# A first and a last group of one sequence, a new order of the pieces around them, and another queue for late weights

## The chip, the cores and the metric

The kernel runs on one core of a Trainium2 chip. What counts is the device time of one execution, in microseconds; of the unchanged kernel three executions were timed. Engines are named as in the profile: PE is TensorE (PEld its weight loads, PEclk the share of its clock that was granted), DVE VectorE, ACT ScalarE, POOL GpSimd, SP SyncE; SP and ACT also issue the transfers (DMAs).

## What is computed

Four layers, one behind the other, on x of 32 sequences x 256 tokens x 256 channels, each with a residual sum and conditioned by one vector per sequence:

```python
x = x + gate * mamba(layernorm(x) * (1 + scale) + shift)[perm]       # layer 0, tokens permuted
x = x + out(silu(film(layernorm(softmax_attention(layernorm(x))))))  # 16 heads of 16
x = x + gate * mamba(layernorm(x) * (1 + scale) + shift)             # layer 2
x = x + out(silu(film(layernorm(linear_attention(layernorm(x))))))   # softmax of q over d, of k over tokens
```

The core of a Mamba layer is a recurrence over the 256 tokens, for 512 channels and 16 states each:

```python
def step(h, inp):                      # h: 512 x 16 per sequence
    dt, B, C, u = inp
    h = h * exp(dt * A) + (dt * u) * B
    return h, sum(h * C, over states)
y = (ys + u * D) * silu(z);  out = y @ W_out
```

before it u, z come from a projection, u through a causal convolution of 4 taps and a silu, and dt, B, C from a projection of u.

## The kernel before

Work is cut into 16 groups of GB = 2 sequences (512 tokens). For each group and Mamba layer there is one *scan* of STEPS = 32 steps: four chunks of 128 channels by eight pairs of states. A step takes two states at once, 2 x 512 columns:

- SP brings the rows of B and C for the two states from bc_scratch in DRAM, broadcast over the partitions (`slice_in`, L1299), into rings of 3 (bs) and 2 (cs) buffers.
- ACT makes exp(dt * A), two activations (L1177), into a ring of 3 (da).
- DVE multiplies dt * u (in PSUM, dxp) by bs into z (L1227), then runs the hardware scan over da and z into hw, a ring of 4 (L1241).
- POOL multiplies hw by cs (L1259) and adds the two states (L1266).
- PE adds the 128x512 result into the chunk's sum in PSUM (L1128); at a chunk's end DVE multiplies that by silu(z) (L1210, `gated`).

Around a scan lie *pieces*: `front0`/`front1` (norm, projection and convolution of a Mamba layer; on DVE L1080), `mid` (projection of B, C and dt, up to dt * u of the first chunk; ends with the scratch write of B and C), `rest` (dt of the other chunks and silu(z), during the scan), `back` (W_out, gate, residual; L1343 on PE, L1381 and L1389 on DVE), `attn_a` and `attn_b` (softmax attention of the group's two sequences; its reductions are L1603, its head products L1510 and L1526, its normalization L1615 and L1617) and `lin_a` and `lin_b` (linear attention). Digits 0 and 1 stand for the first and the second Mamba layer. Pieces run on two lanes with their own buffers: lane A has fronts, back0 and the softmax attentions, lane B mid, rest, back1 and the linear attentions.

Everything is unrolled. PLAN (L527 to L539) lists the *stages*: in each one scan, and the pieces of lane A and B beside it. In the middle, even(i) holds scan (0, i) with attn_b, front1 of group i-1 and rest, back1, lin_a, mid1; odd(i) holds scan (1, i-1) with back0, attn_a of group i, front0 of i+1 and rest, lin_b, mid0. Scans alternate between layers, so 32 scans make 32 stages. The first two and last two stages are special: the second holds both attentions of group 0, and front1 and mid1, for scan (1, 0) can't start before them; the last but one likewise holds both attentions of group 15. The order of each engine's instructions within a stage comes from the table PLACES: each bit of a piece has a place counted in scan steps, and `segment` (L1844) emits whatever has the lowest place. An engine then runs its list in that order and waits on semaphores:

```python
streams = [scan] + [lane_pieces(eng, e, k, lane) for lane in range(2)]
while min(places) < END:
    which = places.index(min(places))
    places[which] = next(streams[which], END)
```

In the *prologue* SP issues the loads of the modulation weights (L1875), all other weights in two parts (L1891), then the writes of taps, bias rows and masks to scratch memory (L1895 to L1902), from which they are read back. PE forms the modulation of all 32 sequences in five products k = 0 to 4 (L1981) in three PSUM banks; DVE waits for the mask writes (L2041), clears the tile mb, then adds the biases to each product (L2048), by which the bank is freed, and builds the coefficients (L2063). After that all engines start on the stages.

Of the kernel before, what the change touches and what calls it, by code (L numbers as in the profile page):

```python
# [103 lines left out]

def front_piece(sem, name):
# [57 lines left out]
def linattn_piece(sem):  # L163
# [35 lines left out]
PLACES = {  # L199
    "first": {  # L200
        "front0": {
            "pe": [4.8, 6.8, 15.633, 15.967, 22.55, 22.8, 23.05, 31.633, 31.967],
            "act": [0.075, 2.7, 6.767, 8.767, 21.6, 23.3, 23.8, 29.433, 29.6, 29.767, 29.933],
            "dve": [1.665, 2.165, 23.665, 25.11, 25.22, 31.497, 31.663, 31.83, 32.163],
            "pool": [2.8, 29.3],
            "sp": [-41.2, -21.6],
        },
        "rest0": {
            "pe": [-66.667, -33.333, 2.767, 3.033, 5.633, 5.967, 9.9, 16.8],
            "act": [0.025, 0.05, 2.3, 2.5, 2.9, 6.433, 8.433, 12.6, 29.267],  # L210
            "dve": [1.165, 10.665, 14.665, 31.997],
            "pool": [2.3, 11.3, 22.217, 22.383],
            "sp": [-80.4, -60.8],
        },
    },
    "second": {
        "attn_a": {
# [17 lines left out]
            "act": [21.35, 21.6, 21.85, 24.35, 24.6, 26.35, 26.6, 26.85, 28.129, 28.157, 28.186, 28.214,  # L235
                    28.243, 28.271, 28.3, 28.329, 28.357, 28.386, 28.414, 28.443, 28.471, 28.5, 28.529,
# [295 lines left out]
for _i in range(2, NG - 1):  # L532
    PLAN += [even(_i), odd(_i)]
# [1605 lines left out]
```

## Time and profile before

| | us |
|---|---|
| three executions: median | 5254.92 |
| lowest, highest | 5250.87, 5263.99 |
| the profiled execution: its time | 5271.6 |
| its span in the profile | 5269.9 |
| first multiply of the first scan | 99.5 |
| from 5172, behind the last scan, to the end | 97.9 |

The profile is of one execution, and all its times count from the start of its span. I cut the span at the first multiply (L1227) of each scan; what lies between two cuts is one stage. A stage that is as long as an engine's work in it is bound by that engine; in one with an idle DVE something else is waited for.

### The profile page before, as it was taken

How to read it: one execution, taken by the hardware profiler on the slowest of the kernel's cores; microseconds unless marked ns; L12 is line 12 of the kernel's file. 1: busy time of each engine (PE TensorE's matmuls, PEld its weight loads, DVE VectorE, ACT ScalarE, POOL GpSimd, SP SyncE). 2: the span in 40 equal slices, each digit the busy share in tenths (PEclk: the TensorE clock that was granted, in tenths of full speed). 3: DMA queues.
4: the chain of work that ended last, by engine and by line, in shares of the span. 5: the costliest groups of instructions: out<-in, count | busy, mean ns of one | idle time of the engine just before them, and what ended most of it. 6: DMA issues, size and time to landing. Idle time of an engine off the chain costs nothing.

```text
span 5269.9 us, 54869 instructions
## 1 busy us (share of the span) xinstructions
PE 4424.5 (84%) x16792; PEld 2410.3 (46%) x16792; DVE 4659.3 (88%) x4552; ACT 3297.2 (63%) x5598; POOL 4054.6 (77%) x2840
## 2 busy tenths in 40 slices
PE   5688888888888888988888898888889888888765
PEld 2344445444444544444454454444444444444433
DVE  3885899989999998999999999999999999897573
ACT  3455576666766666676766666666667676665352
POOL 2864887878888787888878788887878788786472
PEclk8778899989999998998989999999999899898777
DMA  5753676667767676776767677676766667675361
GB/s 192 241 193 127 228 250 219 240 220 244 244 232 245 221 241 219 244 245 222 247 215 244 225 249 241 226 254 211 245 235 240 231 235 258 206 242 182 106 227 55
DMA packets 355050, 1164.53 MB, mean 221 GB/s; under 512 B 39347, under 2 KB 79330, under 8 KB 354758
## 3 DMA queue, kind: packets, MB, share of 16 engines
q1 hardware_dynamic: 309388, 1105.98, 61.4%
q10 hardware_dynamic: 45370, 55.04, 3.3%
q8 instruction: 135, 2.21, 0.2%
q14 instruction: 157, 1.29, 0.1%
HBM read 1140.78 MB, written 20.10 MB: 220 GB/s over the span
## 4 chain that ended last, share of the span: by engine, by line
DVE 44%; PE 28%; issue 14%; ACT 7%; DMA 3%; POOL 3%; ACTq 0%; DVEq 0%; POOLq 0%; SPq 0%
DVE hw L1241 23%; DVE ps L1227 11%; PE ps L1483 4%; PE ps L1128 4%; PE ps L900 4%; PE ps L1343 2%; ACT da L1177 2%; PE ps L909 2%; DMA bs<-bc_scratch 2%; PE ps L1510 2%; DVE mx L1603 2%; ACT L776 2%; POOL hw L1259 2%; DVE stats L826 1%; PE ps L1426 1%
## 5 line engine op out<-in xcount | busy, mean ns | idle before, releaser
L1259 POOL TENSOR_TENSOR hw<-hw,cs 128x1024 f32<-128x1024 f32 x1024 | 2414.2, 2358 | 519.4 <-DVE hw L1241 474.5
L1241 DVE TENSOR_TENSOR_SCAN hw<-da,ps 128x1024 f32<-128x1024 f32 x1024 | 2335.4, 2281 | 27.0 <-PE ps L1128 5.5
L1177 ACT ACTIVATE da<-dt,a_neg 128x510 f32<-128x510 f32 x2048 | 1331.0, 711 | 236.4 <-DVE hw L1241 233.9
L1266 POOL TENSOR_TENSOR hw<-hw 128x512 f32<-128x512 f32 x1024 | 1298.5, 1268 | 69.6
L1227 DVE TENSOR_TENSOR ps<-ps,bs 128x1024 f32<-128x1024 f32 x1024 | 1257.0, 1228 | 68.5 <-DMA bs<-bc_scratch 34.3
L1128 PE MATMUL ps<-hw,ident 128*128 128x512 f32 x2048 | 1150.8, 665 | 64.6 <-POOL hw L1266 64.2
L1128 PEld LDWEIGHTS ps<-hw,ident 128*128 128x128 f32 x2048 | 399.7, 211 | 477.3 <-issue 306.3
L900 PE MATMUL ps<-hT,w_in 128*128 128x512 f32 x1024 | 525.2, 644 | 92.0 <-DVE dt L1088 56.5
L1578 ACT ACTIVATE pts<-ps 128x512 f32<-128x512 f32 x512 | 278.6, 592 | 348.7 <-PE ps L1510 348.7
L776 ACT ACT_TABLE_LOAD x345 | 442.6, 1283 | 6.1
L1483 PE MATMUL ps<-k,q 32*128 32x256 f32 x2048 | 353.1, 470 | 93.9 <-DVE mx L1603 80.9
L1603 DVE TENSOR_REDUCE mx<-ps 128x2 f32<-128x512 f32 x512 | 331.5, 682 | 94.9 <-PE ps L1483 94.6
L900 PEld LDWEIGHTS ps<-hT,w_in 128*128 128x128 f32 x1024 | 195.1, 201 | 369.7 <-issue 205.5
L1483 PEld LDWEIGHTS ps<-k,q 32*128 32x128 f32 x2048 | 207.5, 218 | 303.3 <-DVE mx L1603 244.7
L1510 PE MATMUL ps<-q,k 32*128 32x256 f32 x2048 | 308.6, 421 | 30.1 <-ACT pts L1578 27.3
L1526 PE MATMUL ps<-pts,va 128*32 128x256 f32 x2048 | 285.4, 402 | 5.3 <-ACT pts L1578 4.9
L1111 POOL TENSOR_TENSOR dtx<-dt,u 128x512 f32<-128x512 f32 x128 | 162.5, 1270 | 164.8 <-DVE dt L1088 164.8
L1510 PEld LDWEIGHTS ps<-q,k 32*128 32x128 f32 x2048 | 184.8, 195 | 173.3 <-ACT pts L1578 118.1
L915 PE MATMUL ps<-xd,w_dt 97*128 97x512 f32 x256 | 160.8, 713 | 106.7 <-POOL dtx L1111 71.4
L1343 PE MATMUL ps<-w_out,dtx 128*128 128x256 f32 x1024 | 231.9, 382 | 5.9 <-DVE x_c L1389 3.4
L909 PE MATMUL ps<-u,taps 128*128 128x512 f32 (+3 forms) x512 | 230.4, 593 | 0.0
L1343 PEld LDWEIGHTS ps<-w_out,dtx 128*128 128x128 f32 x1024 | 196.2, 192 | 55.8 <-issue 27.0
(180 smaller groups left out, 5283.1 us busy)
## 6 DMA issues: line engine op xcount, KB each, us to landing
bs<-bc_scratch SPq DMA_DIRECT2D x1024, 512.0 KB, 4.9
cs<-bc_scratch SPq DMA_DIRECT2D x1024, 512.0 KB, 3.7
taps<-taps_scratch SPq DMA_DIRECT2D x32, 512.0 KB, 7.0
xhat<-in_x ACTq DMA_DIRECT2D x16, 512.0 KB, 4.0
gate<-gates_scratch ACTq DMA_DIRECT2D x64, 128.0 KB, 5.8
x_b<-in_x ACTq DMA_DIRECT2D x16, 512.0 KB, 10.3
x_scratch<-x_b ACTq DMA_DIRECT2D x16, 512.0 KB, 3.4
x_c<-x_scratch ACTq DMA_DIRECT2D x16, 512.0 KB, 6.2
```

The costliest lines, as they stand in the source:

```text
L776: nc.scalar.preload_act_table_set(name)
L900: ins = nc.tensor.matmul(side[pc.bank[f"m{m}"]], w_in[l][:, k, m * P:(m + 1) * P], hT[:, k, :], start=(k == 0), stop=(k == DC - 1))
L1128: nc.tensor.matmul(yps, ident[:, :], hw[q % RING][:, 0, :], start=False, stop=(q % PER == PER - 1))\
L1177: ins = nc.scalar.activation(da[q % (AHEAD + 1)][:, k, :, 1:S], dt_[:, c, :].rearrange("p (b s) -> p b s", b=GB)[:, :, 1:S], ACT.Exp, scal ...
L1227: nc.vector.tensor_tensor(z, dxp.unsqueeze(1).broadcast_to([P, 2, T]), bs[s % B_RING][:, :, :], ALU.mult)\
L1241: nc.vector.tensor_tensor_scan(tile[:, :, :].rearrange("p n t -> p (n t)"), da[s % (AHEAD + 1)][:, :, :, :].rearrange("p n b s -> p (n b s)"),
L1259: nc.gpsimd.tensor_tensor(tile[:, :, :], tile[:, :, :], cs[s % C_RING][:, :, :], ALU.mult)\
L1266: nc.gpsimd.tensor_tensor(tile[:, 0, :], tile[:, 0, :], tile[:, 1, :], ALU.add)\
L1343: ins = nc.tensor.matmul(side[pc.bank[key]][:, k * D:(k + 1) * D], dtx[l][:, c, r * P:(r + 1) * P], w_out[l][:, c, :], start=(c == 0), sto ...
L1483: ins = nc.tensor.matmul(banks[hh][:, t * S:(t + 1) * S], q4[rr, h // 4, t * P:(t + 1) * P], k4[rr, h // 4, :], start=True, stop=True)
L1510: ins = nc.tensor.matmul(banks[hh][:, t * S:(t + 1) * S], k4[rr, h // 4, t * P:(t + 1) * P], q4[rr, h // 4, :], start=True, stop=True)
L1603: nc.vector.tensor_reduce(mx[:, :, h // 4, at0], side[pc.bank[f"s{p}{hh}"]].rearrange("p (t s) -> p t s", t=RB), X, ALU.max, negate=True). ...
```

## The change

SIZES makes 17 groups: one of a single sequence, fifteen of two, one of a single sequence. A group of one sequence has everything at half width (`wide(g)` columns instead of 512), its steps too: 2 x 256 columns. There are 34 scans: 30 of full width, and four of half width, which are (0, 0), (1, 0), (0, 16) and (1, 16).

PLAN is new at both ends. The scans start (0, 0), (0, 1), (1, 0), (0, 2) and go on as before; they end (0, 16), (1, 15), (1, 16). Two scans of the same layer can now follow each other, so what hung on alternation (dtx, bc_scratch) goes by the parity of the scan's turn (`slot`), and no stage is flushed any more before the next begins. At the end two linear attentions run at the same time: lin2_a on lane A, with the attention's buffers (`LinBuffers`, `on_a`) and PSUM banks 0 to 2, and lin_b on lane B. The x of the last group stays in x_b, without the trip through x_scratch.

In the prologue the second part of the weights (14 loads) is issued from ACT's queue; SP goes straight on to the scratch writes. DVE's wait for the masks, and the memset of mb behind it, come after the coefficients.

```diff
-NG = B // GB
+SIZES = [1] + [GB] * ((B - 2) // GB) + [1]
+NG = len(SIZES)
+SEQ = [sum(SIZES[:g]) for g in range(NG)]
...
-PLAN = [odd(-1),
-        step((0, 0), [("front0", 1)], [("rest0", 0)], "first"),
-        step((0, 1), [("back0", 0), ("attn_a", 0), ("attn_b", 0), ("front1", 0)],
-             [("mid0", 1), ("rest0", 1), ("mid1", 0)], "second"),
-        odd(1)]
-for _i in range(2, NG - 1):
+LAST = NG - 1
+PLAN = [step(None, [("front0", 0)], [("mid0", 0)], "before"),
+        step((0, 0), [("front0", 1)], [("rest0", 0), ("mid0", 1)], "first"),
+        step((0, 1), [("back0", 0), ("attn_a", 0), ("front1", 0)], [("rest0", 1), ("mid1", 0)], "second"),
+        step((1, 0), [("back0", 1), ("front0", 2)], [("rest1", 0), ("mid0", 2)], "third"),
+        step((0, 2), [("attn_a", 1), ("attn_b", 1), ("front1", 1)],
+             [("rest0", 2), ("back1", 0), ("lin_a", 0), ("mid1", 1)], "fourth"),
+        odd(2)]
+for _i in range(3, LAST):
     PLAN += [even(_i), odd(_i)]
-PLAN += [even(NG - 1),
-         step((1, NG - 2), [("back0", NG - 1), ("attn_a", NG - 1), ("attn_b", NG - 1), ("front1", NG - 1)],
-              [("rest1", NG - 2), ("lin_b", NG - 3)], "last_but_one"),
-         step((1, NG - 1), [], [("back1", NG - 2), ("mid1", NG - 1), ("rest1", NG - 1), ("lin_a", NG - 2),
-                                ("lin_b", NG - 2)], "last"),
-         step(None, [], [("back1", NG - 1), ("lin_a", NG - 1), ("lin_b", NG - 1)], "end")]
+PLAN += [step((0, LAST), [("attn_b", LAST - 1), ("front1", LAST - 1)],
+              [("rest0", LAST), ("back1", LAST - 2), ("mid1", LAST - 1)], "last_but_two"),
+         step((1, LAST - 1), [("back0", LAST), ("attn_a", LAST), ("front1", LAST)],
+              [("rest1", LAST - 1), ("lin_a", LAST - 2), ("lin_b", LAST - 2), ("mid1", LAST)], "last_but_one"),
+         step((1, LAST), [("back1", LAST - 1), ("lin2_a", LAST - 1)], [("rest1", LAST)], "last"),
+         step(None, [("back1", LAST), ("lin2_a", LAST)], [("lin_b", LAST - 1)], "end")]
...
-            follows = scan_now is not None and scan_then is not None and scan_now[0] != scan_then[0]
+            follows = scan_now is not None and scan_then is not None
...
+def slot(l, g):
+    return ORDER.index((l, g)) % 2
...
-            for part in range(2):
-                for dst, src in loads[part]:
-                    sp.dma_start(dst, src).then_inc(loaded[part], 16)
-                total_loads.append(16 * len(loads[part]))
+            for dst, src in loads[0]:
+                sp.dma_start(dst, src).then_inc(loaded[0], 16)
+            total_loads.append(16 * len(loads[0]))
+            later.extend(loads[1])
+            total_loads.append(16 * len(later))
...
+            for dst, src in later:
+                act.dma_start(dst, src).then_inc(loaded[1], 16)
             act.wait_ge(p_dve, DVE_READY)
...
-            dve.wait_ge(masks_out, 48)
-            nc.vector.memset(mb[:, :].bitcast(F32), 0.0)
             nc.vector.memset(small[:, :], 0.0)
+            nc.vector.memset(small_a[:, :], 0.0)
...
+            dve.wait_ge(masks_out, 48)
+            nc.vector.memset(mb[:, :].bitcast(F32), 0.0)
             for k in range(AHEAD + 1):
```

What this moves in three places, as the lists of instructions show it. First, SP's queue in the prologue, from the last load that stays on it. Before:

```order
L1891 DMA w_dt<-in_b_dt 1x512
L1891 DMA w_out<-in_w_out 128x4x256 x2
L1891 DMA w_a_q<-in_w_a_q 128x2x512
L1891 DMA w_a_k<-in_w_a_k 128x2x512
L1891 DMA w_a_v<-in_w_a_v 128x2x256
L1891 DMA w_a_out<-in_w_a_out 128x2x256
L1891 DMA w_l_q<-in_w_l_q 128x2x256
L1891 DMA w_l_k<-in_w_l_k 128x2x256
L1891 DMA w_l_v<-in_w_l_v 128x2x256
L1891 DMA w_l_out<-in_w_l_out 128x2x256
L1895 DMA taps_scratch<-taps 128x1024
L1895 DMA taps_scratch<-k 128x1024
```

and now:

```order
L2122 DMA w_dt<-in_b_dt 1x512
L2128 DMA taps_scratch<-taps 128x1024
L2128 DMA taps_scratch<-k 128x1024
L2131 DMA rows_scratch<-q 5x256 x2
L2133 DMA mask_scratch<-q 32x256
L2134 DMA mask_scratch<-mb 32x256
L2135 DMA key_mask_scratch<-pts 32x256
L2137 DMA rows<-rows_scratch 2x1280
L2142 DMA gates_scratch<-hw 32x256 x2
```

The loads of w_in to w_l_out are gone from between the bias of dt and the taps.

Second, DVE at the second softmax attention of the first group of two sequences. Before, this is in the second stage (mx are the attention's reductions, L1227 and L1241 the two instructions of a step):

```order
L1227 TENSOR_TENSOR ps<-ps,bs 128x1024
L1603 TENSOR_REDUCE mx<-ps 128x2
L1241 SCALAR_TENSOR_TENSOR hw<-da,ps 128x1024
L1603 TENSOR_REDUCE mx<-ps 128x2 x15
L1610 TENSOR_TENSOR q<-q,ps 128x512 x2
L1227 TENSOR_TENSOR ps<-ps,bs 128x1024
L1615 RECIPROCAL rec<-ps 128x16
L1617 TENSOR_TENSOR xhat<-ps,rec 128x256
L1615 RECIPROCAL rec<-ps 128x16
L1617 TENSOR_TENSOR xhat<-ps,rec 128x256
L826 BN_STATS stats<-xhat 128x6 x2
L832 BN_AGGR mv<-stats 128x2 x2
```

and now, where that attention is in the fourth stage (L1829 are the reductions, L1442 and L1457 a step's instructions, L1841 to L1843 the normalization behind the heads' products):

```order
L1829 TENSOR_REDUCE mx<-ps 128x2
L1457 SCALAR_TENSOR_TENSOR hw<-da,ps 128x1024
L1829 TENSOR_REDUCE mx<-ps 128x2 x2
L2014 TENSOR_TENSOR attnT<-ps,blocks 128x256
L1829 TENSOR_REDUCE mx<-ps 128x2 x2
L1031 BN_STATS stats_b<-ps 128x6 x2
L1829 TENSOR_REDUCE mx<-ps 128x2 x2
L1037 BN_AGGR mv_b<-stats_b 128x2 x2
L1829 TENSOR_REDUCE mx<-ps 128x2 x6
L1836 TENSOR_TENSOR q<-q,ps 128x512 x2
L2024 TENSOR_TENSOR x_c<-ps,x_c 128x512
L1841 RECIPROCAL rec<-ps 128x16
```

Before, one step stands between reductions and normalization, and more follow behind; now the last step of the scan stands ahead of most of the reductions, and the normalization behind them follows with none.

Third, PE after the last step of the last scan. Before (L1343 is back1; hT_b belongs to lane B, L1435 and L1426 are projections of a linear attention):

```order
L1128 MATMUL ps<-hw,ident 128x512 x4
L1343 MATMUL ps<-w_out,dtx 128x256 x16
L1411 MATMUL ps<-ident,xhat_b 128x128 x4
L1435 MATMUL ps<-hT_b,w_l_k 128x256 x4
L1418 MATMUL ps<-rows,two_ones 128x512
L1426 MATMUL ps<-w_l_q,hT_b 128x256 x4
L1418 MATMUL ps<-rows,two_ones 128x512
L1426 MATMUL ps<-w_l_v,hT_b 128x256 x4
L1660 MATMUL ps<-ident,xhat_b 128x128 x4
L1668 MATMUL ps<-ident,kT 128x128 x4
```

and now (L1561 is back1, L1660 and L1651 the projections, hT_a belongs to lane A):

```order
L1561 MATMUL ps<-w_out,dtx 128x256 x4
L1636 MATMUL ps<-ident,xhat_b 128x128 x4
L1561 MATMUL ps<-w_out,dtx 128x256 x4
L1660 MATMUL ps<-hT_b,w_l_k 128x256 x4
L1643 MATMUL ps<-rows,two_ones 128x512
L1651 MATMUL ps<-w_l_q,hT_b 128x256 x4
L1636 MATMUL ps<-ident,xhat 128x128 x4
L1660 MATMUL ps<-hT_a,w_l_k 128x256 x4
L1643 MATMUL ps<-rows,two_ones 128x512
L1651 MATMUL ps<-w_l_v,hT_b 128x256 x4
L1643 MATMUL ps<-rows,two_ones 128x512
L1651 MATMUL ps<-w_l_q,hT_a 128x256 x4
```

Before, one linear attention follows the other, from row to row on lane B; now the rows of two alternate.

## Rows read from the trace of the kernel before

**Rows 1.** The profile's page, part 1: busy time of each engine.

```profile
PE 4424.5 (84%) x16792; PEld 2410.3 (46%) x16792; DVE 4659.3 (88%) x4552; ACT 3297.2 (63%) x5598; POOL 4054.6 (77%) x2840
```

**Rows 2.** The page, part 4: the chain that ended last, by engine and by line.

```profile
DVE 44%; PE 28%; issue 14%; ACT 7%; DMA 3%; POOL 3%; ACTq 0%; DVEq 0%; POOLq 0%; SPq 0%
DVE hw L1241 23%; DVE ps L1227 11%; PE ps L1483 4%; PE ps L1128 4%; PE ps L900 4%; PE ps L1343 2%; ACT da L1177 2%; PE ps L909 2%; DMA bs<-bc_scratch 2%; PE ps L1510 2%; DVE mx L1603 2%; ACT L776 2%; POOL hw L1259 2%; DVE stats L826 1%; PE ps L1426 1%
```

**Rows 3.** Stretches: busy us (count) of PE, PEld, DVE, ACT, POOL; PEclk, DMA share, GB/s.

```profile
99.50:242.45 142.95, 97.41 (x198) 42.44 (x197) 122.38 (x86) 72.05 (x111) 121.19 (x72) 0.78 0.75 252
242.45:476.60 234.15, 184.71 (x682) 95.39 (x680) 154.58 (x152) 113.24 (x196) 123.13 (x87) 0.78 0.43 147
476.60:632.30 155.70, 131.93 (x467) 69.32 (x468) 140.40 (x126) 95.25 (x156) 124.38 (x83) 0.87 0.67 224
632.30:778.60 146.30, 129.10 (x513) 69.46 (x511) 143.29 (x138) 100.03 (x173) 126.06 (x87) 0.95 0.72 249
4756.50:5027.40 270.90, 218.59 (x830) 123.82 (x829) 165.20 (x176) 118.69 (x213) 131.98 (x98) 0.80 0.40 134
5172.00:5269.90 97.90, 53.93 (x171) 37.78 (x169) 19.22 (x43) 23.06 (x46) 6.43 (x18) 0.72 0.07 19
```

**Rows 4.** Groups of instructions on VectorE: busy us, mean ns, idle before them.

```profile
L1241 DVE TENSOR_TENSOR_SCAN hw<-da,ps 128x1024 f32<-128x1024 f32 x1024 | 2335.4, 2281 | 27.0 <-PE ps L1128 5.5 <-ACT da L1177 0.9 <-DVE ps L1227 0.2
L1227 DVE TENSOR_TENSOR ps<-ps,bs 128x1024 f32<-128x1024 f32 x1024 | 1257.0, 1228 | 68.5 <-DMA bs<-bc_scratch 34.3 <-ACT ps L1191 8.4 <-ACT da L1177 4.7
L1210 DVE TENSOR_TENSOR dtx<-ps,sz 128x512 f32<-128x512 f32 x128 | 87.1, 680 | 9.4 <-PE ps L1128 9.2
```

**Rows 5.** Groups of instructions on POOL.

```profile
L1259 POOL TENSOR_TENSOR hw<-hw,cs 128x1024 f32<-128x1024 f32 x1024 | 2414.2, 2358 | 519.4 <-DVE hw L1241 474.5 <-DMA cs<-bc_scratch 41.9 <-DVE ps L1227 1.6
L1266 POOL TENSOR_TENSOR hw<-hw 128x512 f32<-128x512 f32 x1024 | 1298.5, 1268 | 69.6
```

**Rows 6.** DMA issues of the whole span: size, median us to landing.

```profile
cs<-bc_scratch SPq DMA_DIRECT2D x1024, 512.0 KB, 3.7
out<-x_c ACTq DMA_DIRECT2D x32, 256.0 KB, 2.7
```

**Rows 7.** Timeline from 20 us: start, duration, engine, line, what.

```profile
24.35 3.60 PE L1981 MATMUL ps<-dtx,x_c 128*32 128x512 f32 x8
39.43 0.42 SPq L1902 DMA_DIRECT2D key_mask_scratch<-pts  x1
46.53 0.27 DVE L2042 MEMSET mb<- 128x256 f32 x1 [23.76 <-DMA key_mask_scratch<-pts]
```

**Rows 8.** The chain of waits of the first 100 us: start, duration, what.

```profile
47.45 8.60 PE ps L1981 x16
61.92 1.42 DVE stats L826 x4
```

**Rows 9.** Stretch of 30 to 40 us, by engine.

```profile
30.00:40.00 10.00, 0.00 (x0) 0.00 (x0) 0.00 (x0) 0.00 (x0) 0.00 (x0) 0.51 1.09 336
```

**Rows 10.** DMA issues of the first 100 us.

```profile
sz<-in_w_mod SPq DMA_DIRECT2D x1, 1024.0 KB, 19.4
```

**Rows 11.** Timeline of VectorE at the end of the first stage.

```profile
223.13 2.28 DVE L1080 SCALAR_TENSOR_TENSOR u<-ps,cols,u 128x510 f32<-128x510 f32 x3
```

**Rows 12.** Stretches of the second stage, by engine.

```profile
350.00:373.00 23.00, 17.69 (x67) 12.16 (x67) 22.42 (x18) 16.47 (x33) 22.07 (x17) 0.93 0.79 264
373.00:394.00 21.00, 15.28 (x65) 8.42 (x64) 12.56 (x19) 1.55 (x3) 2.88 (x2) 0.63 0.25 88
394.00:430.00 36.00, 32.31 (x140) 15.56 (x140) 4.58 (x12) 10.21 (x20) 0.00 (x0) 0.55 0.00 0
430.00:476.60 46.60, 30.85 (x73) 14.80 (x73) 20.56 (x24) 20.26 (x34) 18.82 (x18) 0.83 0.29 96
```

**Rows 13.** Timeline of VectorE after the last scan.

```profile
5186.28 0.75 DVE L826 BATCH_NORM_STATS2 stats_b<-x_c 128x6 f32<-128x256 f32 x2
5226.29 0.75 DVE L826 BATCH_NORM_STATS2 stats_b<-x_c 128x6 f32<-128x256 f32 x2 [0.20 <-DVE x_c L1793]
```

More of the change, by code:

```diff
@@ L509, with wide, tiles, half @@
 }
+def wide(g):
+    return SIZES[g] * S
+def tiles(g):
+    return SIZES[g] * RB
+def half(g, b):
+    return range(RB * b, RB * (b + 1)) if SIZES[g] == GB else range(b, b + 1)
 def step(scan, lane_a, lane_b, table):
-    lanes = [[(name, g) for name, g in lane if 0 <= g < NG] for lane in (lane_a, lane_b)]
-    return scan if scan and 0 <= scan[1] < NG else None, lanes, table
+    lanes = [[(name, g) for name, g in lane if 0 <= g < NG and not (name == "lin_b" and SIZES[g] == 1)]
+             for lane in (lane_a, lane_b)]
+    return scan, lanes, table
 def even(i):
@@ L952, in front_scalar @@
             after(act, prev)
-            if l == 0 and g == 1:
+            if l == 0 and g and g not in X_BY_ATTN:
                 load_x(act, g)
@@ L973, in copy_chunk @@
                 u_is_free(act, l, g, m)
-                nc.scalar.activation(u[:, m, :], side[pc.bank[f"m{m}"]], ACT.Copy).then_inc(pc.next(f"xc{m}"), 1)
+                nc.scalar.activation(u[:, m, 0:wide(g)], side[pc.bank[f"m{m}"]][:, 0:wide(g)], ACT.Copy).then_inc(pc.next(f"xc{m}"), 1)
             def tap(m):
@@ L1033, in mid_scalar @@
             wait_prior(act, "rest", l, g, "d3")
-            nc.scalar.activation(xd[0:DTR + 2 * NS, :], side[pc.bank["xp"]][0:DTR + 2 * NS, :], ACT.Copy)\
+            nc.scalar.activation(xd[0:DTR + 2 * NS, 0:wide(g)], side[pc.bank["xp"]][0:DTR + 2 * NS, 0:wide(g)], ACT.Copy)\
               .then_inc(pc.next("xd"), 1)
-            if l == 1:
+            if l == 1 and g < LAST:
                 keep_result(act, g)
@@ L1056, in rest_scalar @@
                 wait_prior(act, "scan", l, g, f"yg{m}")
-                nc.scalar.activation(sz[:, m, :], side[pc.bank[f"m{IC + m}"]], ACT.Silu).then_inc(pc.next(f"z{m}"), 1)
+                nc.scalar.activation(sz[:, m, 0:wide(g)], side[pc.bank[f"m{IC + m}"]][:, 0:wide(g)], ACT.Silu).then_inc(pc.next(f"z{m}"), 1)
                 yield
@@ L1388, in back_vector @@
-                rb = slice(RB * b, RB * (b + 1))
-                nc.vector.tensor_tensor(x_res[l][:, rb, :], x_res[l][:, rb, :], bank, ALU.add)\
+                if not b and x_of(l, g) is x_c:
+                    dve.wait_ge(xc_in, 16 * g + 16)
+                elif not b and l == 0:
+                    dve.wait_ge(xb_in, 16 * g + 16)
+                elif not b:
+                    dve.wait_ge(at.of("xo"), at.upto(B - 1, "xo"))
+                dve.wait_ge(pc.of(f"mul{b}"), pc.upto(n, f"mul{b}"))
@@ L1390, in back_vector @@
+                rb, x = slice(half(g, b)[0], half(g, b)[-1] + 1), x_of(l, g)
+                nc.vector.tensor_tensor(x[:, rb, :], x[:, rb, :], bank, ALU.add)\
                   .then_inc(pc.next(f"x{b}"), 1)
@@ L1701, in lin_scalar @@
             for c in range(DC):
-                nc.scalar.activation(hT_b[:, c, 0:S], side[pc.bank["h"]][:, c * S:(c + 1) * S], ACT.Identity,
+                nc.scalar.activation(w.ln.hT[:, c, 0:S], side[pc.bank["h"]][:, c * S:(c + 1) * S], ACT.Identity,
                                      bias=col("l_norm_b", c), scale=col("l_norm_w", c))\
```

1036 lines of the change are left out of this document (612 added, 424 removed), and 38 rows, old and new, of the table PLACES.

## The prediction

> **What bounds it now.** I read the engine totals first: VectorE is busy for 4659.3 of 5269.9 us, PE for 84%, POOL for 77% [rows 1]. The chain of waits has VectorE in front with 44%, above all the scan (L1241, 23%) and the multiply ahead of it (L1227, 11%) [rows 2]. So wherever a scan runs without a stop, VectorE sets the pace. The stretches between the first multiplies of successive scans show where it doesn't [rows 3]. The even stage from 632.3 lasts 146.3 us with VectorE at work for 143.3 of them: nothing is to be had there. The edges are different: the first scan starts only at 99.5, the second scan's stage takes 234.2 us with 154.6 of VectorE, the last scan but one 270.9 with 165.2, and after 5172 another 97.9 us run with 19.2. The change works on these edges, so I cut the span in three: 632.3 us with the first three scans, 27 stages up to 4756.5 (14 even, 13 odd; 4124.2 us), and 513.4 us of end.
>
> **A half-width step.** A full step is one multiply (1.228) and one scan (2.281) on VectorE, 3.51 us [rows 4], and 2.358 + 1.268 = 3.63 on POOL [rows 5]. At half width the multiply becomes one of 128x512: 0.680, by L1210's row, the same operation. Between 1.228 and 0.680 lie 0.55 us for 512 elements, so about 0.13 of each is fixed; the scan then is (2.28 - 0.13)/2 + 0.13 = 1.20 (bounds: 1.14 if all of it halves, 1.73 if it loses only the multiply's 0.55). VectorE: 1.95 with gaps. POOL: 1.27 for the multiply by C, by L1266's row of that output size, 0.72 for the add of 256 columns (same slope; bounds 0.63 and 1.27) and 0.05 of gap, 2.04. I take 2.04 a step, 65 us for 32. A third limit is the ring of two C slices: two steps must hold a multiply (1.27), the hand-over (about 0.2) and a landing. The 512 KB slice lands in 3.7, a 256 KB store in 2.7 [rows 6]. At 2.7 a step needs 2.1 us, at 3.7 it needs 2.6. I take the first, the nearer in bytes.
>
> **Prologue.** SP issues its scratch writes behind the 14 later loads of weights: key_mask_scratch goes out at 39.43, and VectorE, which waits for it ahead of the modulation adds, stands for 23.8 us until 46.53 [rows 7]. PE's third product ends at 27.95 (24.35 + 3.60) [rows 7], and its last two, 16 instructions, start only at 47.45, when the adds have freed a bank [rows 8]. The change sends the 14 loads from ACT's queue, so that the scratch writes follow SP's own loads, and moves the wait behind the adds. Then the last two products of 3.6 each follow at once, to 35.1; from PE's end (56.05) to the first work of all engines (61.92) it is 5.9 now [rows 8]. That makes 41; with some PE clock lost (granted 0.51 in 30 to 40 us, where PE idles now [rows 9]) and the mask wait I take 43 (41 to 47, the upper end with masks no earlier than now). From there to the first multiply 37.6 us pass now (61.9 to 99.5) for two sequences; a single one halves the columns of each product and activation, not the fixed parts and the hops of the transfers: 23 (22 to 26). First scan at 66 instead of 99.5.
>
> One row speaks against moving the loads: in 30 to 40 us the DMA engines are at a share of 1.09, and the last modulation weight took 19.4 us to land [rows 9, 10]. If both queues share these engines, it lands some 7 us later, near 31.5, just when PE gets to it in the sum above, so I add nothing. The Trainium skill's "DMA: Bandwidth & Descriptors" (section "Issuing engines are not separate DMA queues") says that transfers started by different engines run on the same 16 engines and interleave, so that only the issue time is saved. By that rule the scratch writes land hardly earlier, and the time is the second rival's.
>
> **First four scans.** *First* (one sequence, layer 0): 65 us of steps, but the next scan waits for a chain: the last convolutions of the next group, on VectorE at 223.13 [rows 11], are 19.3 us ahead of that scan's start at 242.45. In the new order they stand at step 27.5, so 27.5 x 2.04, 4 for VectorE's other pieces, and 19.3: 80 (77 to 88), against 142.95. *Second* (two sequences): one attention, a half-width front, the other pieces, like the stage from 476.6, which has 140.4 of VectorE in 155.7 [rows 3]. Six half-width convolutions (three of full width take 2.28 [rows 11]) and a half back piece save VectorE some 3; with the smaller chain I take 150 (145 to 157). *Third* (one sequence, layer 2): as the first with a back piece more, 83 (78 to 91). *Fourth* (two sequences): two attentions, a linear attention, a front and the next scan's start. The order puts most of the second attention's reductions and all of its products behind the scan's last step, so that no scan is left to run beside them: 147 us to there; then the reductions, as in 373 to 394 without a scan's step (17), the heads' products, as in 394 to 430, where POOL has nothing (36), and the tail with front1 and mid1, as from 430 to 476.6 (46.6) [rows 12]: 247 (235 to 260). With 66 ahead of them, 626 against 632.3: the old second stage's stop is kept, and one scan more is done.
>
> **Middle.** 14 odd and 13 even stages instead of 13 and 14. The first odd one has no linear attention yet, like 476.6 to 632.3: 155.7 for 146.3 [rows 3], **+9.4**.
>
> **End.** *Last but two* (one sequence, layer 0) has attn_b, front1 and mid1 of the last full group beside it. That chain took 126 us from 350 to 476.6, with a scan's steps between [rows 12]; here the steps are half as long: 115 (105 to 128). *Last but one* (two sequences) has one attention, a half-width front and both linear attentions: 155.7 as above and one linear attention more for VectorE. Two of these, a back piece (some 2.8) and a gate (0.7) are the 19.2 after 5172, so 7.8 each: 163 (158 to 172). *Last* (one sequence): 65 of steps with back1 and a linear attention beside them, and a restart: 78 (74 to 85). *After the scan*: 97.9 now; two linear attentions in a row take 40.0 (5186.28 to 5226.29) and 40.8 of it, and 2.8 the store [rows 13]. The change puts one on each lane, in other banks, and PE's order interleaves them. One chain alone would be 9 (gate and half a back1, of 14.3 now) + 40 + 2.8 = 52; PE is shared (53.9 of the 97.9 [rows 3]), so 60 (52 to 66). Sum 416 against 513.4: **-97.4**.
>
> **Sum.** -6.3 + 9.4 - 97.4 = -94.3 on the profiled execution's 5271.6 us, thus 5177. That execution is 16.7 above the median of 5254.92, so against the median **5160**. All the terms' bounds at once would make 5104 to 5238; as they hardly fall on one side together, I take 5115 to 5205 for this case.
>
> **Rivals.**
> - *The ring paces half-width steps.* POOL waited 41.9 us in all for C slices in 1024 full steps [rows 5]; half as long a step asks twice as often. If a slice of half the size still lands in 3.7, a step takes 2.6: 128 x 0.55 = 70 us more, 5230. For it: from 2.7 and 3.7 follows that 1.7 of a landing don't shrink with the bytes. Against: the nearer row is 2.7. Chance 0.12.
> - *The prologue gains less.* The 16 DMA engines are the limit there, not SP's queue, and masks and taps land where they land now. First scan 5 to 20 us later than in my sum: 5165 to 5180. Chance 0.12.
> - *The edges run better.* PE is granted only 0.78 and 0.80 of its clock in the two long stages [rows 3]. If it is granted more beside half-width steps, and heads slip in between steps, the fourth and the last but two lose 45 us more: 5115. Chance 0.12.
> - *The half-width stages don't get shorter*, which would make it slower: their length is set by the pieces beside them, which belong to full-width groups and which the next scan waits for. Then the first, third, last but two and last take as long as their full counterparts, (142.95 - 80) + (155.7 - 83) + (146.3 - 115) + (144.6 - 78) = 234 more: 5394. It decides from 24 us per half-width stage on, where the gain is gone. For it: the last 19.3 us of the first stage are such a chain. Against: that stage's VectorE, 122.4, holds 112.3 of steps (32 x 3.51) and only 10 of pieces. Chance 0.05, for all prices about that point.
> - That the change isn't in effect: the order shows it at each place; no chance.
>
> **The numbers.** My forecast has 0.59. Less than about 0.3% (16 us) can't be told from no change here. The forecast and the rivals on the prologue and the edges are faster (0.83), the ring's 0.12 nearly whole, of the fourth 0.01: faster 0.94, same 0.02, slower 0.04. The range takes in all but the fourth and what lies outside the bounds: 5100 to 5230.
>
> **What would show it.** First multiply of the first scan at 62 to 72 us; half-width steps 2.0 to 2.2 apart, with POOL hardly waiting for cs; the second to fifth scan starting near 146, 296, 379 and 626; no scan step for some 100 us at the end of the fourth stage; even and odd stages as they are; the last four pieces near 115, 163, 78 and 60, with PE alternating between hT_a and hT_b at the end. Wrong would be half-width stages of over 100 us among the first and the last, steps of 2.5, a first scan after 80, or middle stages changed by over 1 us each.

## The result, and the profile after

| | before | after |
|---|---|---|
| median, us | 5252.9 | 5184.78 |
| runs | 4, 5250.81 to 5263.99 | 4, 5175.03 to 5193.36 |
| ratio, 95% interval | | 0.986, 0.984 to 0.988 |
| profiled execution: span, us | 5269.9 | 5185.9 |

The change makes the kernel 68 us faster. The forecast was 5160, within 5100 to 5230: the sign and the range held, and the measured median is 25 us above the forecast, so over a quarter of the forecast gain didn't come.

The stages of the changed kernel, cut as before at the first multiply of each scan (columns as in [rows 3]; the line of the multiply is now L1442), first those at the front, then those at the end:

```profile
67.20:161.55 94.35, 59.92 (x153) 30.71 (x152) 69.45 (x86) 64.73 (x119) 68.33 (x72) 0.81 0.62 201
161.55:307.50 145.95, 117.67 (x430) 61.26 (x430) 135.02 (x117) 89.28 (x149) 121.27 (x79) 0.84 0.68 232
307.50:401.80 94.30, 66.79 (x199) 40.72 (x200) 71.74 (x95) 62.32 (x117) 69.56 (x75) 0.83 0.66 206
401.80:637.40 235.60, 189.50 (x763) 103.07 (x761) 156.51 (x168) 126.74 (x219) 128.82 (x95) 0.83 0.46 155
4757.60:4883.15 125.55, 106.70 (x448) 65.63 (x446) 86.42 (x117) 77.11 (x152) 73.43 (x82) 0.85 0.47 153
4883.15:5050.10 166.95, 135.82 (x567) 81.30 (x566) 149.41 (x156) 107.88 (x194) 125.49 (x96) 0.91 0.61 206
5050.10:5132.60 82.50, 51.74 (x180) 34.07 (x178) 70.66 (x93) 53.04 (x108) 66.75 (x73) 0.82 0.64 204
5132.60:5185.90 53.30, 36.39 (x167) 27.86 (x165) 18.48 (x44) 21.00 (x46) 9.17 (x21) 0.92 0.09 28
```

These are the four first scans' stages, the last two scans but one, the last scan's steps, and what follows them. Beside the forecast:

| piece | forecast | measured | difference |
|---|---|---|---|
| start of the first scan | 66 | 67.2 | +1.2 |
| first (half) | 80 | 94.4 | +14.4 |
| second | 150 | 146.0 | -4.0 |
| third (half) | 83 | 94.3 | +11.3 |
| fourth | 247 | 235.6 | -11.4 |
| last but two (half) | 115 | 125.6 | +10.6 |
| last but one | 163 | 167.0 | +4.0 |
| last (half) | 78 | 82.5 | +4.5 |
| after the scan | 60 | 53.3 | -6.7 |

The differences sum to +23.9, nearly all of the miss against the median; the half-width stages alone make +40.8, and the fourth stage and the end take back 18.1 of it. The 27 stages in between took 4120.2 us where the sum has 4133.6. Most of that belongs to the execution of before: its 13 odd stages took 159.4 on average, the 13 that answer to them now 157.8, with the same instructions, and the three kernels further down that change the prologue alone take 4105.2 to 4109.3 for the same 27 stages as before, not 4124.2. That execution lay 16.7 us above the median it was compared with, the one of after (5187.66 us) 2.9 above its own.

The half-width instructions took what was estimated. Groups of the changed kernel, with shapes kept apart (128 steps of half width; the last column is idle time ahead of them and what ended it):

```profile
L1442 DVE TENSOR_TENSOR ps<-ps,bs 128x512 f32<-128x512 f32 x128 | 89.2, 697 | 37.8 <-DMA bs<-bc_scratch 32.2 <-ACT ps L1406 3.2
L1457 DVE TENSOR_TENSOR_SCAN hw<-da,ps 128x512 f32<-128x512 f32 x128 | 155.8, 1217 | 19.8 <-PE ps L1343 16.7
L1474 POOL TENSOR_TENSOR hw<-hw,cs 128x512 f32<-128x512 f32 x128 | 162.6, 1270 | 78.4 <-DMA cs<-bc_scratch 40.8 <-DVE hw L1457 35.9 <-DVE ps L1442 0.8
L1482 POOL TENSOR_TENSOR hw<-hw 128x256 f32<-128x256 f32 x128 | 92.9, 726 | 9.1
```

0.697, 1.217, 1.270 and 0.726 us stand against 0.68, 1.20, 1.27 and 0.72. But VectorE waited 32.2 us for bs and POOL 40.8 us for cs in these 128 steps; POOL's waits for cs in all 1024 full steps of before are 41.9 [rows 5]. In the third stage alone (the list of waits from 307.5 to 401.8: total, times, longest):

```profile
DVE ps L1442 <- DMA bs<-bc_scratch: 17.3, 19, 2.5
POOL hw L1474 <- DMA cs<-bc_scratch: 14.3, 19, 1.8
```

and the transfers of that stretch (count, size, median us to landing):

```profile
cs<-bc_scratch SPq DMA_DIRECT2D x31, 256.0 KB, 3.7
bs<-bc_scratch SPq DMA_DIRECT2D x29, 256.0 KB, 4.0
```

A quarter of a megabyte takes 3.7 to 4.0 us to land, no less than the 3.7 of half a megabyte [rows 6]. With two C buffers a step then needs about (1.27 + 3.7 + 0.3)/2 = 2.6 us, with 0.3 as an estimate of the hand-over. The starts of the steps are 2.57 apart in the median there and 2.58 in the last scan.

The prologue, in the timeline of the changed kernel:

```profile
23.83 7.03 PE L2218 MATMUL ps<-dtx,x_c 128*32 128x512 f32 x16
25.89 1.20 SPq L2135 DMA_DIRECT2D key_mask_scratch<-pts  x1
30.70 3.60 PE L2218 MATMUL ps<-sz,x_c 128*32 128x512 f32 x8
40.09 0.27 DVE L2304 MEMSET mb<- 128x256 f32 x1
40.43 0.75 DVE L1031 BATCH_NORM_STATS2 stats<-xhat 128x6 f32<-128x256 f32 x2
```

The key masks are issued at 25.89 instead of 39.43 [rows 7], PE's products run through (L2218, to 34.3), and when VectorE comes to the memset of mb at 40.09 the masks are there: no idle time stands beside it. All engines start at 40.4, not 61.9 [rows 8]. The chain from there to the first scan took 26.8 us, over the 23 of the sum:

```profile
40.00:50.00 10.00, 5.08 (x11) 3.66 (x12) 1.40 (x9) 2.42 (x5) 1.27 (x4) 0.50 0.36 122
```

PE has only half its clock (0.50, that is 1.2 GHz) in 40 to 50, after a pause in its work from 36.2 to 44.3, and the transposes and projections of front0 lie in that stretch. What this costs shows on one group of projections: first 12 of them now, then four of the same a little later, at the full clock again, then the 12 of before, twice as wide and at the full clock (1.00 from 74 to 80):

```profile
48.67 5.38 PE L1105 MATMUL ps<-hT,w_in 128*128 128x256 f32 x12 [0.66 <-ACT hT L1170]
55.61 1.03 PE L1105 MATMUL ps<-hT,w_in 128*128 128x256 f32 x4
74.23 5.42 PE L900 MATMUL ps<-hT,w_in 128*128 128x512 f32 x12 [1.11 <-ACT hT L965]
```

The 12 of half width took as long as those of full width. At the pace of the four they would have taken some 3.1 us (an estimate, three times 1.03), so some 2.3 of the 3.8 us lie here; the rest was not traced.

### The profile page after: what moved, and what is told of

Same layout as the page of the kernel before. It is cut to its first block, busy times and chain, and to the rows that moved or that the text cites. A ratio compares the mean times of both kernels' runs of the same rounds, so it can differ in the third digit from the quotient of the medians.

```text
span 5185.9 us, 56373 instructions
## 1 busy us (share of the span) xinstructions
PE 4386.8 (85%) x17064; PEld 2431.1 (47%) x17064; DVE 4677.8 (90%) x4717; ACT 3387.6 (65%) x5826; POOL 4085.3 (79%) x2984
## 4 chain that ended last, share of the span: by engine, by line
DVE 42%; PE 25%; issue 15%; ACT 8%; POOL 5%; DMA 4%; ACTq 0%; DVEq 0%; POOLq 0%; SPq 0%
DVE hw L1457 22%; DVE ps L1442 10%; PE ps L1343 4%; PE ps L1708 4%; PE ps L1105 3%; POOL hw L1474 3%; ACT da L1392 2%; PE ps L1561 2%; PE ps L1114 2%; ACT L980 2%; DMA bs<-bc_scratch 2%; DVE mx L1829 2%; PE ps L1735 2%; DMA cs<-bc_scratch 1%; DVE stats L1031 1%
## 5 line engine op out<-in xcount | busy, mean ns | idle before, releaser
L1474 POOL TENSOR_TENSOR hw<-hw,cs 128x1024 f32<-128x1024 f32 (+1 forms) x1088 | 2427.6, 2231 | 546.7 <-DVE hw L1457 464.5
L1457 DVE TENSOR_TENSOR_SCAN hw<-da,ps 128x1024 f32<-128x1024 f32 (+1 forms) x1088 | 2345.3, 2156 | 42.0 <-PE ps L1343 19.8
L1392 ACT ACTIVATE da<-dt,a_neg 128x510 f32<-128x510 f32 (+1 forms) x2176 | 1363.1, 686 | 285.9 <-DVE hw L1457 283.2
L1482 POOL TENSOR_TENSOR hw<-hw 128x512 f32<-128x512 f32 (+1 forms) x1088 | 1311.7, 1206 | 74.2
L1442 DVE TENSOR_TENSOR ps<-ps,bs 128x1024 f32<-128x1024 f32 (+1 forms) x1088 | 1267.6, 1165 | 102.2 <-DMA bs<-bc_scratch 63.6
L1343 PE MATMUL ps<-hw,ident 128*128 128x512 f32 (+1 forms) x2176 | 1162.8, 635 | 107.1 <-POOL hw L1482 106.6
L1343 PEld LDWEIGHTS ps<-hw,ident 128*128 128x128 f32 x2176 | 417.2, 209 | 510.8 <-issue 280.3
L1105 PE MATMUL ps<-hT,w_in 128*128 128x512 f32 (+1 forms) x1088 | 531.4, 620 | 101.1 <-DVE dt L1293 58.5
L1829 DVE TENSOR_REDUCE mx<-ps 128x2 f32<-128x512 f32 x512 | 331.5, 681 | 70.1 <-PE ps L1708 69.7
L1316 POOL TENSOR_TENSOR dtx<-dt,u 128x512 f32<-128x512 f32 (+1 forms) x136 | 164.2, 1207 | 178.3 <-DVE dt L1293 177.3
L1120 PE MATMUL ps<-xd,w_dt 97*128 97x512 f32 (+1 forms) x272 | 164.2, 689 | 105.8 <-POOL dtx L1316 82.3
L1561 PE MATMUL ps<-w_out,dtx 128*128 128x256 f32 x1024 | 232.4, 382 | 2.4 <-DVE dtx L1425 2.0
L1114 PE MATMUL ps<-u,taps 128*128 128x510 f32 (+6 forms) x544 | 229.9, 565 | 0.0
L1561 PEld LDWEIGHTS ps<-w_out,dtx 128*128 128x128 f32 x1024 | 196.2, 192 | 51.5 <-issue 26.2
```

Of the source, the lines that this page charges most:

```text
L1105: ins = nc.tensor.matmul(side[pc.bank[f"m{m}"]][:, 0:wide(g)], w_in[l][:, k, m * P:(m + 1) * P], hT[:, k, 0:wide(g)], start=(k == 0), stop ...
L1343: nc.tensor.matmul(yps[:, 0:wide(g)], ident[:, :], pair(hw[q % RING], g)[:, 0, :], start=False, stop=(q % PER == PER - 1))\
L1392: ins = nc.scalar.activation(pair(da[q % (AHEAD + 1)], g)[:, k, :].rearrange("p (b s) -> p b s", b=SIZES[g])[:, :, 1:S], dt_[:, c, 0:wide( ...
L1442: nc.vector.tensor_tensor(pair(z, g), dxp[:, 0:wide(g)].unsqueeze(1).broadcast_to([P, 2, wide(g)]), pair(bs[s % B_RING], g), ALU.mult)\
L1457: nc.vector.tensor_tensor_scan(line(hw[s % RING], g), line(da[s % (AHEAD + 1)], g), line(z, g), 0.0, ALU.mult, ALU.add).then_inc(pc.next(f ...
L1474: nc.gpsimd.tensor_tensor(tile, tile, pair(cs[s % C_RING], g), ALU.mult)\
```

## Experiments

**The C ring in half-width scans.** Each of the two C buffers is used as two, while a scan has half width:

```diff
+            if SIZES[g] == 1:
+                return c_half[s % 4], 16 * (STEPS // 4) * HALVES.index((l, g)) + 16 * (s // 4) + 16
...
+            at0 = T * (s // 2 % 2) if SIZES[g] == 1 else 0
+            return t[:, at0:at0 + 2 * wide(g)]
```

> The changed kernel with the two C buffers split in four half buffers during the four half-width scans (full-width scans keep two). Theory: half-width steps of 2.6 to 2.7 us are paced by the ring of two C slices, (1.27 + 3.6 landing + 0.4)/2. With four, POOL sets 2.0 to 2.1 us a step; the first stage falls from 94.4 to about 82, the third from 94.3 to 84, the last but two from 125.6 to 121, the last scan from 82.5 to 69: some 39 us less in all, about 5146. Rival, transfers: the rate would rise, so that a landing grows as steps get shorter; step 2.5, total 5175. Rival, pieces: the chain of front and mid for the next scan sets the stage; steps shorten, the stages of the first three only by some 4 us each.

5172.84 us, ratio to before 0.983 (0.981 to 0.985), against 0.986 (0.984 to 0.988) of the change: some 12 us, a third of what was expected, and the two intervals overlap, so it's the stages below that carry the argument. In two of them the step fell as the theory said. In the timeline of VectorE in the first stage (L1444 the multiply, L1459 the scan):

```profile
127.18 1.22 DVE L1459 TENSOR_TENSOR_SCAN hw<-da,ps 128x512 f32<-128x512 f32 x1 [4.08 <-PE ps L1345]
128.43 0.70 DVE L1444 TENSOR_TENSOR ps<-ps,bs 128x512 f32<-128x512 f32 x1
129.17 1.22 DVE L1459 TENSOR_TENSOR_SCAN hw<-da,ps 128x512 f32<-128x512 f32 x1
130.42 0.70 DVE L1444 TENSOR_TENSOR ps<-ps,bs 128x512 f32<-128x512 f32 x1
131.15 1.22 DVE L1459 TENSOR_TENSOR_SCAN hw<-da,ps 128x512 f32<-128x512 f32 x1
132.41 0.70 DVE L1444 TENSOR_TENSOR ps<-ps,bs 128x512 f32<-128x512 f32 x1
```

Undisturbed steps are 1.99 us apart, and in the third stage POOL waits for VectorE where it waited for cs:

```profile
POOL hw L1484 <- DVE hw L1459: 7.1, 7, 1.7
DVE ps L1444 <- DMA bs<-bc_scratch: 6.2, 5, 2.5
```

The steps' median fell from 2.57 to 2.18 in the third stage and from 2.58 to 2.27 in the last scan; the stages from 94.3 to 88.7 and, for the last scan's steps, from 82.5 to 74.5. The ring of bs was not changed, yet VectorE's waits for it in the third stage fell from 17.3 to 6.2. The rival on transfers was right that a landing grows, from 3.7 to 4.4 us for a C slice of the third stage, but the steps got shorter all the same. The first stage stayed at 92.5 and the last but two at 123.3, where the median step is still 2.58: as small a gain as the rival on pieces gave. Together the four stages are 17.8 us shorter; the 27 stages in the middle, the same in both kernels, took 4129.7 for 4120.2 in the profiled executions, which hides part of it.

In the first stage the waits only changed their place: VectorE no longer waited for bs, but longer for reductions. In the changed kernel (first two rows) and with the C halves:

```profile
DVE hw L1457 <- PE ps L1343: 6.5, 3, 2.6
DVE ps L1442 <- DMA bs<-bc_scratch: 4.4, 7, 1.7
DVE hw L1459 <- PE ps L1345: 10.3, 4, 4.1
```

The row at 127.18 is one of these stops: the scan waits 4.08 us for a reduction on PE (L1345), which stands behind a front's projection and convolution of full width (6.6 us together).

**The hw ring in half-width scans.** The same for the four hw buffers, on top of the C halves and of the tables of the experiment after this one:

```diff
+            at0 = T * (q // RING % 2) if SIZES[g] == 1 else 0
+            return hw[q % RING][:, :, :].rearrange("p n t -> p (n t)")[:, at0:at0 + 2 * wide(g)]
...
+                ring = 2 * RING if SIZES[g] == 1 else RING
```

> The kernel with C halves and the tables of the middle, and the ring of four hw buffers split in eight halves in half-width scans. Theory: in the first stage the scan stops for 4 to 6 us each time PE runs a full-width front piece in one block and the reductions of four short steps wait; with eight the stops go, the longest gaps between steps fall from 5 to 6 us to under 4, and the first stage from 93.9 to 86: about 5134. Rival: the stops come from VectorE's own full-width pieces (convolutions) or from bs; no change in any stage, 5144.

The first stage:

```profile
66.20:152.20 86.00, 59.43 (x150) 32.46 (x150) 69.56 (x85) 60.99 (x113) 67.68 (x72) 0.78 0.66 214
```

86.0 for 93.9 without it, as expected, and no wait for a reduction is left on VectorE, where it was 10.5 us with both edits below. The gaps between steps didn't go under 4 as the theory had it: the five longest are still 4.1 to 6.1 us; one of them holds a wait of 4.2 for dxp. The last but two stayed at 125.4, though its median step is now 1.99 for 2.58: that stage is not set by steps. In the changed kernel its chain of waits runs through attn_b's products, front1 and mid1, mostly on PE (busy for 106.7 of 125.55); no run tried that chain apart. As a whole, 5141.9 us, 0.977 (0.975 to 0.978), where 5134 was expected and the rival had 5144: only 2 below the kernel of both edits, so the total doesn't show the first stage's gain.

**The third and fourth stages by the tables of the middle.**

```diff
-        step((1, 0), [("back0", 1), ("front0", 2)], [("rest1", 0), ("mid0", 2)], "third"),
-        step((0, 2), [("attn_a", 1), ("attn_b", 1), ("front1", 1)],
-             [("rest0", 2), ("back1", 0), ("lin_a", 0), ("mid1", 1)], "fourth"),
+        step((1, 0), [("back0", 1), ("attn_a", 1), ("front0", 2)], [("rest1", 0), ("mid0", 2)], "odd"),
+        step((0, 2), [("attn_b", 1), ("front1", 1)],
+             [("rest0", 2), ("back1", 0), ("lin_a", 0), ("mid1", 1)], "even"),
```

> The changed kernel with attn_a of group 1 moved from the fourth stage into the third, both with the order tables of the middle (odd and even). Theory: the fourth stage is long (235.6) because two attentions, front1 and mid1 run one after the other on lane A, and some 85 us of it have no scan step; with one attention it is an even stage of 147, and the third becomes about 125 (its pieces keep PE busy for some 115): 272 for 330, about 5127. Rival: the third stage is set by its pieces and lasts as long as a full odd stage, 156 to 163, so that only some 25 us are left: 5160. Rival: no change, because the next scan waits for the same chain wherever it starts.

5160.46 us, 0.982 (0.980 to 0.983). The two stages:

```profile
312.20:454.70 142.50, 118.41 (x468) 75.20 (x469) 88.62 (x126) 79.59 (x157) 71.42 (x84) 0.81 0.42 130
454.70:600.00 145.30, 124.45 (x497) 66.50 (x496) 141.95 (x138) 99.67 (x173) 124.28 (x85) 0.96 0.73 245
```

287.8 us for 329.9. The fourth is an even stage like the others, as expected. The third is neither 125 nor that of a full stage but 142.5: PE is busy for 118.4 of it at 0.81 of its clock, and gaps of 8 to 17 us stand between single steps. What they wait for at each place was not tried apart. The two stages gained 42 us, the median only 24, which is the first rival's 5160: in the profiled executions the second stage and the middle took 10 us more than in the changed kernel.

**Both edits,** the C halves and the tables of the middle.

> The two edits of the other kernels of this set together. Theory: the third stage is then set by its pieces and not by steps, so the C halves count only in the first and in the two late stages (-29), the tables -58: about 5098. If the two add up without overlap: 5088. If half-width steps don't get shorter beside the pieces: 5127.

5144.15 us, 0.979 (0.977 to 0.980), some 45 us above the theory, but by the edits' own gains (about 12 and 24 against the change) near their sum. With the attention in it, the third stage keeps its length (146.5), so the C halves count in the others only.

**The prologue alone, in the kernel before.** Three kernels: both parts, the moved wait alone, the moved loads alone.

```diff
-            dve.wait_ge(masks_out, 48)
-            nc.vector.memset(mb[:, :].bitcast(F32), 0.0)
...
+            dve.wait_ge(masks_out, 48)
+            nc.vector.memset(mb[:, :].bitcast(F32), 0.0)
             for k in range(AHEAD + 1):
```

```diff
+            for dst, src in later:
+                act.dma_start(dst, src).then_inc(loaded[1], 16)
             act.wait_ge(p_dve, DVE_READY)
```

> The kernel before with the prologue of the change alone (14 loads from ACT's queue, the wait for the masks behind the coefficients); groups, stages and tables as before. Theory: all engines start at about 40.4 instead of 61.9, and the chain to the first multiply takes the 37.6 us of two sequences, or some 2 more where PE's clock has fallen in between: first scan at 78 to 81, nothing else changes: 5232 to 5236. Rival: what is gained waits later, at the first use of a late weight: first scan at 80, but the stage behind it longer, 5245 and above.

> The kernel before with only the wait for the masks moved behind the coefficients; all loads stay on SP's queue. Theory: PE's five products run through to 35 and the coefficients are done at 40, but the key masks are still issued at 39.4 behind the 14 loads and land at 46.4, so that all engines start at 46.8, 6 later than with both parts: first scan at 84 to 87. Rival: SP's queue is not what holds the masks, they land by 41; first scan at 79, the move of the loads was worth nothing.

> The kernel before with only the 14 loads moved to ACT's queue; VectorE still waits for the masks ahead of the modulation adds. Theory: the masks are issued at 26 and land near 33, the adds follow, PE's last two products run from 34 to 41, all engines start at 47: first scan at 84 to 87, so that either part alone gives two thirds of what both give. Rival (the 16 DMA engines are full until 40 us whichever queue issues, so that the masks land at 43 to 46 as before): all engines start at 58 to 62, first scan at 96 to 99.

| kernel | all engines start | first scan | median, ratio (95%) |
|---|---|---|---|
| before | 61.9 | 99.5 | |
| both | 41.0 | 79.1 | 5234.72, 0.996 (0.994 to 0.997) |
| wait alone | 46.4 | 84.5 | 5234.26, 0.995 (0.993 to 0.996) |
| loads alone | 54.8 | 92.8 | 5252.18, 0.998 (0.997 to 1.000) |

Both together did what was expected. Of 20.4 us at the first scan, the wait is worth 15.0 alone and the loads 6.7 alone. These are starts in one profiled execution each; the medians can't tell both from the wait alone, and the loads alone hardly from before. With the wait alone, the masks come out as late as before and VectorE waits for them behind the coefficients:

```profile
38.81 0.42 SPq L1902 DMA_DIRECT2D key_mask_scratch<-pts  x1
46.05 0.27 DVE L2066 MEMSET mb<- 128x256 f32 x1 [6.79 <-DMA key_mask_scratch<-pts]
```

With the loads alone the first scan starts at 92.8, between my theory's 84 to 87 and its rival's 96 to 99: 6 us off the one, 3 off the other. The masks are issued 12.8 us earlier than before, but the last of what VectorE waits for has landed only at 39.07:

```profile
26.64 0.60 SPq L1903 DMA_DIRECT2D key_mask_scratch<-pts  x1
39.07 0.27 DVE L2045 MEMSET mb<- 128x256 f32 x1 [17.43 <-DMA key_mask_scratch<-pts]
```

12.4 us behind the issue, where it was 7.1 before [rows 7]. So the earlier place in the queue gave 7.5 us of the 12.8; the rest went into the longer landing. The Trainium skill's "DMA: Bandwidth & Descriptors" (section "Issuing engines are not separate DMA queues") says that transfers of two engines run on the same 16 engines and interleave; the longer landing agrees with that. What was saved here is time of issue, that of the 14 loads which stood ahead of the scratch writes on SP, and 7.5 us of it reached the landing: not nothing, as my second rival had it by that sentence of the Trainium skill.

**The two linear attentions at the end, one behind the other.**

```diff
+PLACES["end"]["lin2_a"] = {e: [x + 5 for x in places] for e, places in PLACES["end"]["lin2_a"].items()}
```

> The changed kernel with the last linear attention (lin2_a of the last group) put behind lin_b in the order of every engine, in its own buffers as before. Theory: what follows the last step then is two linear attentions of 36 to 40 us in a row instead of two that share the engines: 53 becomes 84 to 88, 5216 to 5219 in all. Rival: PE is the limit with both on it, so that a row of two takes only some 10 us more, 5195.

5229.12 us, 0.994 (0.992 to 0.995). What follows the last step:

```profile
5130.30:5218.50 88.20, 50.23 (x167) 36.18 (x165) 18.45 (x45) 23.97 (x48) 9.13 (x21) 0.69 0.05 17
```

88.2 us for 53.3, at the top of the 84 to 88 expected, PE busy for 50.2 where it was for 36.4, at 0.69 of its clock instead of 0.92 (last row of the stages above). The two lanes are worth 35 us there, half of the change's gain; by the medians it is 44, and the total lies 10 us above the 5216 to 5219 expected.

## Why the forecast held, and where it failed

- **Prologue: right in kind, and in the number by luck.** 67.2 for 66. The start of all engines came 2.6 earlier than forecast, the chain behind it was 3.8 longer, by the estimate above more than half of it for PE's half clock, and the two misses nearly cancel. The wait that moved gave more than the queue; the sum had them as one step.
- **The half-width step: the durations right, the pace wrong.** This is the step that failed: "at 2.7 a step needs 2.1 us, at 3.7 it needs 2.6. I take the first, the nearer in bytes." The 2.7 is the landing of a store to DRAM; the slice is a load from DRAM onto 128 partitions, and the row of the same kind had 3.7. The slice lands in 3.7 to 4.0, and the median step was 2.57 to 2.58 in three of the four stages, by the prediction's own signs (steps of 2.5) a sign of being wrong. In the third and the last this is the first rival's mechanism. Its price was off, though: 70 us for four stages, where these took 40.8 more than forecast and splitting the C buffers took back 17.8 of that. Only the third stage (5.6) and the last (8.0) were paced by the ring; the first and the last but two had other limits behind it.
- **First stage: mis-sized by 14.4.** The term was 27.5 steps of 2.04, 4 for other pieces, and a chain of 19.3. The last convolutions start at 141.35, 74.2 into the stage instead of 60, and the chain behind them took 20.2: the whole miss lies in the steps. Undisturbed they were 1.99 apart, but VectorE waited 6.5 us for reductions, held up by PE's pieces of full width, and 4.4 for bs. Eight hw halves and four C halves bring the stage to 86.0.
- **Last but two: mis-sized by 10.6.** 126 us of chain, from the second stage of before, was shortened to 115 for the shorter steps beside it; it took 125.6, and took as long with steps of 1.99. This is the fourth rival's mechanism, in one of its four places, at a third of its price there (146.3 - 115 = 31).
- **Second and last but one: right** within 4 us. **Middle:** 13.4 under the sum. The sum stands on an execution that ran long there; with the 4105.2 to 4109.3 of the three other kernels and the +9.4 it would be 4115 to 4119, against 4120.2. The +9.4 itself was low: the first odd stage took 164.5 us, not 155.7.
- **Fourth: right in kind, better by 11.4.** VectorE's timeline:

```profile
544.00 2.27 DVE L1457 TENSOR_TENSOR_SCAN hw<-da,ps 128x1024 f32<-128x1024 f32 x1
584.83 0.26 DVE L1841 RECIPROCAL rec<-ps 128x16 f32<-128x16 f32 x1 [17.80 <-PE ps L1759]
595.51 0.69 DVE L1853 TENSOR_TENSOR x_b<-ps,x_b 128x512 f32<-128x512 f32 x1 [8.27 <-PE ps L1651]
637.41 1.22 DVE L1442 TENSOR_TENSOR ps<-ps,bs 128x1024 f32<-128x1024 f32 x1
```

The last scan starts at 544.00, and the next step comes at 637.41: 91 us without a step, as forecast. But the heads' products and the normalization, 36 us in the sum, were through at 587.2, 28 behind the last reduction (559.3):

```profile
560.50:587.20 26.70, 22.78 (x146) 12.76 (x145) 3.61 (x10) 10.03 (x20) 0.00 (x0) 0.90 0.03 11
```

PE was granted 0.90 of its clock there; before, it was 0.55 in 394 to 430 [rows 12], and busy for 32.3 instead of 22.8 us with nearly the same instructions. With the first of the two attentions moved into the third stage, the stop is gone.
- **After the scan: right in kind, better by 6.7.** lin_b (x_c, stats_b) and lin2_a (x_b, stats) on VectorE, their first and last instructions:

```profile
5138.62 0.74 DVE L1031 BATCH_NORM_STATS2 stats_b<-x_c 128x6 f32<-128x256 f32 x2
5146.50 0.75 DVE L1031 BATCH_NORM_STATS2 stats<-x_b 128x6 f32<-128x256 f32 x2
5176.67 0.69 DVE L2024 TENSOR_TENSOR x_c<-ps,x_c 128x512 f32<-128x512 f32 x1 [1.59 <-PE ps L1651]
5181.68 0.69 DVE L2024 TENSOR_TENSOR x_b<-ps,x_b 128x512 f32<-128x512 f32 x1 [4.32 <-PE ps L1651]
```

38.7 us for the one and 35.9 for the other, in the place of 40.0 and 40.8 one after the other [rows 13], and 8 apart at the start.

So the range held with the help of luck: +40.8 of the half-width stages and -18.1 of the fourth stage and the end have opposite signs, and the second of these came beside a higher granted clock of PE, which the forecast had left to a rival.

Where the gain comes from, in the two profiled executions: the first scan starts 32.3 earlier; from there to the end of the fourth stage four scans take 570.2 where three took 532.8, 37.4 more; the middle takes 4.0 less, though it has one odd stage for an even one; the end takes 428.3 for 513.4, 85.1 less. That makes 84.0, the difference of the two spans. It is more than the 68 of the medians because the execution of before lay 16.7 above its median.

The experiments divide it in another way. The prologue alone makes 5234.72 (0.994 to 0.997 of before), and the whole change without the two lanes at the end 5229.12 (0.992 to 0.995). So what the half-width groups and the new order add to the prologue, without the lanes, is some 6 us that these runs can't tell from nothing. No run has the lanes without the half-width groups.

## What to carry to other kernels

Halving the columns of a step here nearly halved what the engines do (the scan from 2.281 to 1.217 us), but not the landing of the loads that feed it (3.7 us for both sizes): look whether a ring that just covers a full-width step needs more slots for half-width ones; the old buffers split in two have the room. Next look for work of full width in the order of the same engines, which now holds up nearly twice as many steps (full-width steps were 3.59 us apart where nothing stopped them, half-width ones 1.99). At a program's edges, ask first which chain the next stage waits for; two independent chains on separate buffers were worth more here (35 us) than both split rings together (12 and 2 by the medians).

## What I had not expected of the hardware

- Slices of 256 KB, broadcast from DRAM to 128 partitions, landed in 3.7 to 4.0 us in the third stage of the changed kernel, those of 512 KB in 3.7 over the kernel before (medians).
- Stages of the same instructions differ by 7.5 us beside a different granted clock of PE, though VectorE has the same work and is the busiest engine; two odd stages of the changed kernel:

```profile
948.20:1111.40 163.20, 144.10 (x536) 80.07 (x537) 146.32 (x145) 107.93 (x182) 128.77 (x93) 0.89 0.67 220
1257.65:1413.30 155.65, 134.23 (x534) 75.38 (x535) 145.96 (x144) 105.83 (x179) 126.82 (x91) 0.95 0.66 227
```

163.2 us at a granted 0.89, 155.65 at 0.95. Of its 13 odd stages with these instructions, the two under 0.90 took 159.6 and 163.2, the five above 0.93 took 155.7 to 157.7; one at 0.91 took 155.1, so the clock isn't all of it. What sets the clock in one and not in the other the runs do not show, and nothing was tried for it.
- Fastest by its median is the kernel with both rings split and the tables of the middle in the third and fourth stages: 5141.9 us, 0.977 of before. It can't be told from the one without the hw halves (5144.15, 0.979).
